# DLRM tower: feature copies in runs of neighbouring classes, more one-hot sets on ScalarE, and a moved row group

## The diff under test

1. Four PSUM banks (`work_ps`) instead of two hold table results. The results of two neighbouring tables are copied by one instruction that writes two neighbouring slots of `feat` for each sample (five copies of 128x1024, one of 128x512). The copies of the row groups write the three or four neighbouring slots of a sample in a run, instead of one slot for all samples after the other. The dense features are transposed into `rows_ps`, and TensorE's waits for free banks follow.
2. ScalarE makes two one-hot sets instead of one for each of the last nine tables, VectorE one fewer.
3. The row group (2, 0) is transposed behind the gram of tile 0, and of tile 3 the groups (3, 2) and (3, 3), instead of (3, 3) alone, come behind the pairs of tile 2.

```diff
--- before.py
+++ after.py
@@ -21,7 +21,7 @@
 TABLE_RING, HI_RING, LO_RING = 4, 3, 2
 HOT_RING, ACT_RING = 9, 4
 
-ACT_CHUNKS = [1] * len(ONE_HOT)
+ACT_CHUNKS = [1, 1, 2, 2, 2, 2, 2, 2, 2, 2, 2]
 
 ID_BATCHES = [(0, 1), (1, 4), (4, len(ONE_HOT))]
 
@@ -33,7 +33,7 @@
 
 FIRST_FILL = [[], [], [], [], [], [(0, 0)], [(0, 1), (0, 2)], [(0, 3)], [(1, 0)], [(1, 1)], [(1, 2)]]
 
-FILL = [([(1, 3)], []), ([(2, 0), (2, 1), (2, 2)], [(2, 3)]), ([(3, 0), (3, 1), (3, 2)], [(3, 3)]), ([], [])]
+FILL = [([(1, 3), (2, 0)], []), ([(2, 1), (2, 2)], [(2, 3)]), ([(3, 0), (3, 1)], [(3, 2), (3, 3)]), ([], [])]
 
 GRAM_BLOCKS = [(0, 16), (16, 32)]
 
@@ -113,13 +113,11 @@
 
         gram_ps = ps("gram_ps", [P, P // 4, STAT])
         rows_ps = ps("rows_ps", [P, 2, 4, P])
-        left_ps = ps("left_ps", [P, 4, P])
-        right_ps = ps("right_ps", [P, 4, P])
-        turn_ps = ps("turn_ps", [P, 4, P])
-        out_ps = ps("out_ps", [P, 4, P])
-
-
-        hot_ps = [left_ps[:, :, :].rearrange("p a b -> p (a b)"), right_ps[:, :, :].rearrange("p a b -> p (a b)")]
+        work_ps = ps("work_ps", [P, 4, 4, P])
+        left_ps, right_ps, turn_ps, out_ps = (work_ps[:, n, :, :] for n in range(4))
+
+
+        hot_ps = work_ps[:, :, :, :].rearrange("p n a b -> p n (a b)")
         h1_ps = [left_ps[:, 0, :], right_ps[:, 0, :], left_ps[:, 1, :], right_ps[:, 1, :]]
         h2_ps = [out_ps[:, 0, :], left_ps[:, 2, :]]
         y_ps = out_ps[0:1, 1, :]
@@ -229,12 +227,12 @@
                 pe.wait_ge(ident_ready, 1)
                 pe.wait_ge(dense_in, 16)
                 for t in range(TILES):
-                    last = nc.tensor.transpose(turn_ps[:, t, :], dense_sb[:, t, :], ident[:, :])
+                    last = nc.tensor.transpose(rows_ps[:, 0, t, :], dense_sb[:, t, :], ident[:, :])
                 last.then_inc(dense_turned, 1)
 
             def hot_products(q):
-                if q >= 2:
-                    pe.wait_ge(hot_feat_ready, q)
+                if q >= 4 and q % 2 == 0:
+                    pe.wait_ge(hot_feat_ready, 1 + (q - 2) // 2)
                 for k in range(chunks(q)):
                     if k == 0:
                         pe.wait_ge(lo_ready, q + 1 if q == 0 else q + 2)
@@ -248,14 +246,16 @@
                         at = act_chunks_before(q) + k - dve_chunks(q)
                         pe.wait_ge(act_hot_ready, at + 1)
                         moving = act_hot[:, at % ACT_RING, :]
-                    nc.tensor.matmul(hot_ps[q % 2], table_hi[:, q % HI_RING, k, :], moving, start=k == 0, stop=False)
-                    nc.tensor.matmul(hot_ps[q % 2], table_lo[:, q % LO_RING, k, :], moving,
+                    nc.tensor.matmul(hot_ps[:, q % 4, :], table_hi[:, q % HI_RING, k, :], moving, start=k == 0, stop=False)
+                    nc.tensor.matmul(hot_ps[:, q % 4, :], table_lo[:, q % LO_RING, k, :], moving,
                                      start=False, stop=k == chunks(q) - 1).then_inc(hot_used, 1)
 
             def turn_rows(groups):
                 for t, g in groups:
                     n = t * NG + g
                     pe.wait_ge(gathered[t][g], 16 * len(GROUPS[g]))
+                    if n == 0:
+                        pe.wait_ge(hot_feat_ready, 1)
                     if n >= 2:
                         pe.wait_ge(feat_ready, n - 1)
                     for s, c in enumerate(GROUPS[g]):
@@ -266,7 +266,7 @@
                 if first == 0:
                     pe.wait_ge(feat_ready, (t + 1) * NG)
                     if t == 0:
-                        pe.wait_ge(hot_feat_ready, 1 + NQ)
+                        pe.wait_ge(hot_feat_ready, 1 + (NQ + 1) // 2)
                         pe.wait_ge(spare_zero, 1)
                     if t >= 1:
                         pe.wait_ge(gram_ready, t)
@@ -386,21 +386,25 @@
 
             def keep_dense():
                 act.wait_ge(dense_turned, 1)
-                src = turn_ps[:, :, :].rearrange("d t b -> d (t b)")
+                src = rows_ps[:, 0, :, :].rearrange("d t b -> d (t b)")
                 nc.scalar.copy(dense_t[:, :], src).then_inc(dense_t_ready, 1)
                 nc.scalar.copy(feat[:, 0:BATCH, 0], src).then_inc(hot_feat_ready, 1)
 
-            def keep_class(q):
+            def keep_classes(q):
+
                 act.wait_ge(hot_used, chunks_before(q + 1))
-                nc.scalar.copy(feat[:, 0:BATCH, 1 + q], hot_ps[q % 2]).then_inc(hot_feat_ready, 1)
+                first = q - q % 2
+                nc.scalar.copy(feat[:, 0:BATCH, 1 + first:2 + q],
+                               hot_ps[:, first % 4:q % 4 + 1, :].rearrange("d s b -> d b s")
+                               ).then_inc(hot_feat_ready, 1)
 
             def keep_rows(groups):
                 for t, g in groups:
                     n = t * NG + g
                     act.wait_ge(rows_turned, n + 1)
                     c0, k = GROUPS[g][0], len(GROUPS[g])
-                    nc.scalar.copy(feat[:, t * P:(t + 1) * P, c0:c0 + k].rearrange("d b s -> d s b"),
-                                   rows_ps[:, n % 2, 0:k, :]).then_inc(feat_ready, 1)
+                    nc.scalar.copy(feat[:, t * P:(t + 1) * P, c0:c0 + k],
+                                   rows_ps[:, n % 2, 0:k, :].rearrange("d s b -> d b s")).then_inc(feat_ready, 1)
 
             def relu1_even(t):
                 if t == 0:
@@ -431,7 +435,8 @@
 
                 if q == 1:
                     keep_dense()
-                keep_class(q)
+                if q % 2 == 1 or q == NQ - 1:
+                    keep_classes(q)
                 keep_rows(FIRST_FILL[q])
             keep_rows(FILL[0][0])
             keep_rows(FILL[0][1])
```

## The computation

```python
e = jnp.stack([tbl_0[ids[:, 0]], tbl_1[ids[:, 1]], ..., tbl_25[ids[:, 25]]], axis=1)   # 512 x 26 x 128
combined = jnp.concatenate([dense[:, None, :], e], axis=1)                            # 512 x 27 x 128
interactions = jnp.einsum('bfd,bgd->bfg', combined, combined)
flat = interactions[:, iu0, iu1]                     # upper triangle, 351 pairs
h = jnp.concatenate([dense, flat, dense], axis=1)    # 512 x 607
h = jnp.maximum(h @ W_top1 + b_top1, 0.0)            # 512
h = jnp.maximum(h @ W_top2 + b_top2, 0.0)            # 256
y = h @ W_top3
```

## The kernel as it stood

| what | value |
|---|---|
| time, median of 3 runs | 123.62 us (120.06 to 124.71) |
| the profiled execution: its time, its span | 119.97 us, 118.2 us |
| busy TensorE, VectorE, ScalarE, GpSimd | 99.9, 65.5, 60.8, 75.8 us |
| chain that ended last, by engine | PE 43%, DVE 27%, issue 11%, DMA 9%, ACT 4% |
| copies to `feat` from the table results (L395, L391) | 12, 1112 to 1205 ns each by group |
| copies to `feat` from the row groups (L402) | 16, 1116 ns on average |
| a one-hot set on VectorE (L466) | 89, 481 ns each, about 0.41 us apart |
| a one-hot set on ScalarE (L378, then L384) | 11, 724 ns + 633 ns |
| copy of 128x512 from PSUM to a dense tile (L390) | 578 ns |

### Profiler output for the unedited kernel

How to read it: one execution, slowest core, us unless ns; L and a number is a source line. 1 busy time by engine, 2 the same in 40 slices (tenths; PEclk the granted TensorE clock), 3 DMA queues, 4 the chain that set the end, 5 groups by cost and what they waited for, 6 DMA issues and landing times.

```text
span 118.2 us, 3445 instructions
## 1 busy us (share of the span) xinstructions
PE 99.9 (85%) x1508; PEld 84.3 (71%) x1508; DVE 65.5 (55%) x141; ACT 60.8 (51%) x80; POOL 75.8 (64%) x67
## 2 busy tenths in 40 slices
PE   0059965999999999999997559999799797999993
PEld 0047844788888888888885338898589695998990
DVE  3188999669999999999900061115120171117311
ACT  4077869569996899976706020111770029311220
POOL 2777788777887889878777776777777730000000
PEclk9999999599999999999999955799999999999999
DMA  1799999728446995001121221221211210000000
GB/s 41 269 310 389 395 389 358 262 58 250 130 170 203 331 242 159 22 25 44 40 54 44 54 62 50 56 61 50 65 46 50 71 46 6 0 6 6 0 6 1
DMA packets 6365, 14.24 MB, mean 121 GB/s; under 512 B 1838, under 2 KB 2990, under 8 KB 6350
## 3 DMA queue, kind: packets, MB, share of 16 engines
q1 hardware_dynamic: 4430, 10.09, 25.7%
q0 software_dynamic: 1920, 3.94, 11.8%
HBM read 14.01 MB, written 0.00 MB: 119 GB/s over the span
## 4 chain that ended last, share of the span: by engine, by line
PE 43%; DVE 27%; issue 11%; DMA 9%; ACT 4%; SPq 4%
DVE hot L466 17%; DMA table<-tbl 9%; PE gram_ps L276 8%; DVE table_lo L456 7%; PE left_ps L307 5%; PE right_ps L307 5%; PE out_ps L320 4%; PE left_ps L320 3%; PE left_ps L251 3%; PE rows_ps L262 3%; PE left_ps L252 2%; PE left_ps L302 2%; PE turn_ps L287 2%; ACT feat L402 2%; SPq L184 2%
## 5 line engine op out<-in xcount | busy, mean ns | idle before, releaser
L221 POOL DMA_INDIRECT rows<-tbl,ids_sb x60 | 75.0, 1251 | 19.5 <-issue 18.0
L466 DVE TENSOR_SCALAR hot<-hot_ids_sb,row_no 128x512 fp32r<-128x512 int16 x89 | 36.6, 481 | 3.1 <-DMA hot_ids_sb<-hot_ids 2.6
L251 PE MATMUL left_ps<-hot,table_hi 128*128 128x512 f32 x48 | 21.2, 442 | 9.6 <-DVE table_lo L456 7.2
L402 ACT COPY feat<-rows_ps 128x512 f32<-128x512 f32 (+1 forms) x16 | 16.9, 1116 | 7.6 <-PE rows_ps L262 7.3
L252 PE MATMUL left_ps<-hot,table_lo 128*128 128x512 f32 x48 | 20.5, 427 | 0.0
L251 PEld LDWEIGHTS left_ps<-hot,table_hi 128*128 128x128 f32 x48 | 10.0, 209 | 12.0 <-DVE table_lo L456 7.2
L456 DVE TENSOR_TENSOR table_lo<-table,table_hi 128x1280 fp32r<-128x1280 f32 (+2 forms) x12 | 15.2, 1267 | 3.0 <-PE left_ps L252 1.7
L276 PE MATMUL gram_ps<-feat 128*32 128x26 f32 x1024 | 13.6, 194 | 3.5 <-issue 2.8
L367 ACT CAST table_hi<-table 128x1280 fp32r<-128x1280 f32 (+2 forms) x12 | 12.9, 1078 | 6.4 <-DMA table<-tbl 6.4
L251 PE MATMUL right_ps<-hot,table_hi 128*128 128x512 f32 x41 | 16.2, 394 | 0.0
L252 PE MATMUL right_ps<-hot,table_lo 128*128 128x512 f32 x41 | 16.0, 390 | 0.0
(11 more groups left out here) (48 smaller groups left out, 106.4 us busy)
## 6 DMA issues: line engine op xcount, KB each, us to landing
table<-tbl SPq DMA_DIRECT2D x6, 640.0 KB, 4.2
table<-tbl SPq DMA_DIRECT2D x4, 512.0 KB, 8.7
rows<-tbl,ids_sb POOLq DMA_INDIRECT x60, 4.9
hot_ids_sb<-hot_ids SPq DMA_DIRECT2D x1, 896.0 KB, 10.4
w1p<-w_pairs SPq DMA_DIRECT2D x1, 702.0 KB
table<-tbl SPq DMA_DIRECT2D x2, 256.0 KB, 4.2
w1d<-w_dense SPq DMA_DIRECT2D x1, 512.0 KB
w_sb<-w SPq DMA_DIRECT2D x1, 512.0 KB, 8.7
```

Source lines behind the costliest of these rows:

```text
L221: nc.gpsimd.indirect_dma_start(rows[:, t, c - GATHER0, :], None, tables[f - 1], bass.IndirectOffsetOnAxis(ap=ids_sb[:, t, f - 1:f], axis=0 ...
L251: nc.tensor.matmul(hot_ps[q % 2], table_hi[:, q % HI_RING, k, :], moving, start=k == 0, stop=False)
L402: nc.scalar.copy(feat[:, t * P:(t + 1) * P, c0:c0 + k].rearrange("d b s -> d s b"), rows_ps[:, n % 2, 0:k, :]).then_inc(feat_ready, 1)
L466: nc.vector.tensor_scalar(hot[:, n % HOT_RING, :], hot_ids_sb[:, q, :], row_no[:, counts.index(chunks(q)), k:k + 1], None, ALU.is_equal).t ...
```

## Timing with the edit

Faster: a run takes 2.7% less time than it did.

The changed kernel took 117.49 us (median of 10 runs, 116.13 to 119.12), the kernel before 122.37 us in the same rounds (119.37 to 126.13). The ratio is 0.9725, with a 95% interval of 0.9655 to 0.9796: 2.75% faster. The medians are over fast and slow runs alike and lie 4.0% apart, while the ratio and its interval are of the fast runs alone. The profiled execution took 116.45 us; its span is 114.7 us, 3.5 us shorter than the 118.2 us of before.

What follows compares the result with a forecast made beforehand. The tables bound the kernel until about 62 us; gains of 4.4 us were capped at 2.1 us by the last gather, plus 0.9 us from earlier gathers: 3.0 us off, 123.62 to 120.6 us, between 117.0 and 124.0.

Steps and rivals of the forecast that it cites:

- two terms: Whole kernel: 2.1 us that can be gained with the gathers unchanged, and 0.9 us from gathers coming forward.
- the 0.9 us of the gathers: GpSimd's gathers, further apart while VectorE is busy, come forward by perhaps 0.9 us when VectorE has less work.
- the gathers hold the end: Last gather, issued at 95.05 us, lands at 97.7; all behind is unchanged, so only 2.1 us can be gained.
- The early wait: Third table no longer waits 2.46 us for the dense copy; 1.5 us of it survives ScalarE's load.
- the forecast's sum: Whole kernel: 3.0 us off, from 123.62 to 120.6 us, with TensorE waiting for the last gather.
- ScalarE's load: Table phase: nine added sets bring 12.2 us; cheaper copies give some back; ScalarE fills to TensorE's pace, may set it.
- the upper bound of the forecast: Paired class copies on ScalarE save up to 6 us, if a pair costs what one copy cost.
- The row groups: Two row groups leave the path with their 0.83 us waits: about 1.7 us at tile 1's end, 1.2 at tile 2's.
- less VectorE work: Taking nine one-hot sets (about 3.7 us) from VectorE should bring the gathers forward, by perhaps 0.9 us.
- busy without a gap: Table phase before the change, until about 62 us: TensorE and VectorE both busy for 8.00 of 8.00 us.
- The way to a slower time: Table phase: double-cost pairs leave ScalarE 3 us over TensorE's pace, clock falls, about 126.5 us; slower by over 2%: 0.13.

## Looking back

### Why the forecast held, and where its reasoning was off

The kernel became 2.75% faster (ratio 0.9725, 0.9655 to 0.9796), and its profiled span 3.5 us shorter. The forecast was 3.0 us less, 2.4%, from 123.62 to 120.6 us. The measured 117.49 us lies 3.1 us under that and near the lower end of the range (117.0 us): the kernel before took 122.37 us over ten runs and not the 123.62 us of three, and the medians fell by 4.9 us. The size of the gain was forecast nearly right, but one of its two terms, the 0.9 us of the gathers, for a wrong reason.

**The main cause.** The time falls because TensorE comes to the last row group 3.79 us earlier (99.79 to 96.00 us in the two profiles), and because the last gather comes forward as well, from 95.05 to 93.45 us. Everything behind that group needs it, and a gather lands 2.6 us after its issue. Before, the last one had landed at 97.7 us, 2.1 us ahead of its use, so 2.1 us was all that faster engines could have gained without it. In the changed kernel TensorE waits 0.25 us for it, so without the 1.60 us it would have waited about 1.85 us. That the gathers hold the end was forecast, and runs show it in three ways. With the four banks and paired copies alone the tables ended 3.0 us earlier than before and the span stayed where it was (118.1 us), with a wait of 1.58 us for the last gather. With one ScalarE set per table instead of two, all else as changed, the tables ended 2.0 us earlier than in the changed kernel, yet the time was 1.017 of before: the last gather was issued at 98.8 us and TensorE waited 2.48 and 2.10 us. The same kernel without its last seven gathers had a span of 114.9 instead of 122.2 us (the lowest times were 112.28 and 122.01 us).

**The early wait.** The forecast was that the third table would no longer wait 2.46 us, and that 1.5 us would be left at the end of the tables. It starts at 17.33 instead of 19.15 us, without a wait, and 1.04 us is left. The clock also stays up where it fell to 0.79 on average before (20 to 28 us, behind that wait). The stretch of the kernel before (PE, PEld, DVE, ACT, POOL busy, clock, DMA share, GB/s):

```profile
20.00:28.00 8.00, 8.00 (x30) 6.40 (x29) 5.76 (x12) 5.40 (x8) 6.17 (x7) 0.79 0.60 168
```

From 20.66 to 24.05 us TensorE's eight matmuls there start 0.41 to 0.43 us apart, and those around them 0.22 to 0.26 us apart; the clock row of the page has its slice there at about half speed (1.2 of 2.4 GHz). That is about 1.5 us, an estimate from these rows, and the forecast's sum did not count it. With one ScalarE set per table the tables end 3.0 us earlier, more than the 2.46 us of the wait; with two it is 1.04 us. What takes the rest back is ScalarE.

**ScalarE's load.** The twenty sets cost 27.2 us instead of 15.0 us, as forecast (12.2 us more). The row copies halved (1188 to 588 ns), as forecast. Undone alone, they left the tables to end at 62.83 instead of 60.92 us. The paired class copies were mis-sized: two of five cost 1.7 times what one copy did. Timeline of the changed kernel:

```profile
19.19 1.28 ACT L397 COPY feat<-work_ps 128x1024 f32<-128x1024 f32 x1
27.87 2.01 ACT L397 COPY feat<-work_ps 128x1024 f32<-128x1024 f32 x1
37.39 1.18 ACT L397 COPY feat<-work_ps 128x1024 f32<-128x1024 f32 x1
47.63 2.04 ACT L397 COPY feat<-work_ps 128x1024 f32<-128x1024 f32 x1
56.94 1.16 ACT L397 COPY feat<-work_ps 128x1024 f32<-128x1024 f32 x1
```

The pairs lie in slots 1-2, 3-4, 5-6, 7-8 and 9-10 of a sample of 28 slots of 4 bytes, 112 bytes. The cheap ones (1.16 to 1.28 us) are those whose two slots lie in one block of 16 bytes; the pairs 3-4 and 7-8 cross from one block to the next and cost 2.01 and 2.04 us, 1.7 times a single copy of about 1.18 us. The same two pairs took 2.00 to 2.04 us in every other kernel with paired copies. The row groups start at slots 12, 16, 20 and 24, never cross, and cost as much as a copy to a dense tile (588 against 573 ns). In the Trainium skill, "SBUF — State Buffer", section "Door 1: The DMA port swizzle", SBUF is said to have lines of 16 bytes, where accesses reach the full rate only with at least two of them to the same line; the trace agrees, with 1.18 against 2.01 us. No run here moved the pairs to other slots. So the saving on class copies was 4.2 us (13.0 to 8.8 us in total), not the 6 us that was the upper bound of the forecast.

**The row groups.** Forecast: 1.7 us at the end of tile 1 and 1.2 us at the end of tile 2. Measured, as growth of the lead: 1.46 us (1.29 to 2.75) and 0.56 us (3.23 to 3.79), the second cut by 0.25 us of wait for the last gather. A further 0.48 us came in tile 2's gram. The forecast gave both ends to the moved groups, which were to leave the path with their transposes. That holds at tile 1. At tile 2 the moved group is still transposed ahead of the first layer. With the old placement put back alone, the stretch from the first to the last row group took 2.77 us at tile 1 and 2.78 us at tile 2, against 1.82 and 2.72 us in the changed kernel and 3.28 us at both in the kernel before. So about 0.5 us at each end came from the shorter copies, 0.95 us at tile 1 from the placement, and next to nothing from it at tile 2. With the old placement the last group was turned at 98.40 us instead of 96.00 us; 0.6 of these 2.4 us were there at the end of the tables.

**Why the gathers came forward: the step that was wrong.** The forecast gave 0.9 us to "less VectorE work". It came to 1.60 us, and less work is not seen to bring it. With the nine added ScalarE sets left out, VectorE made the same 80 sets as in the changed kernel, but the last gather was issued at 96.9 us, later than before the change, and the lowest time was 0.994 of before. The difference is that VectorE then had its high parts in time and ran on without a pause (8.00 of 8 us from 28 to 52 us). In the changed kernel ScalarE is full, VectorE waits 4.8 us for it, and the gathers use these pauses. The forecast took VectorE to be busy without a gap in the table phase before, but from 20 to 28 us it was busy for 5.76 of 8 us: it waited 2.2 us for TensorE, and the four gathers from 22.29 to 27.02 us took 0.95 to 0.97 us each. Taking away the early wait took away this pause as well, which the forecast missed: with the four banks and the paired copies alone, the 17th gather was issued at 29.32 us instead of 27.33 us, and the last at 96.3 us instead of 95.05 us.

The seven kernels that issue all sixty gathers, each in its one profile, by VectorE's waits for other engines between 20 and 60 us:

| kernel | VectorE's waits | sets on VectorE | last gather issued |
|---|---|---|---|
| changed, row copies slot by slot | 6.7 | 80 | 91.7 |
| changed | 4.8 | 80 | 93.45 |
| changed, row groups placed as before | 4.8 | 80 | 94.0 |
| before | 2.2 | 89 | 95.05 |
| changed, added sets left out | 0.8 | 80 | 96.9 |
| before, four banks and paired copies | none | 89 | 96.3 |
| changed, one ScalarE set per table | none | 89 | 98.8 |

The last three, with next to no pauses, do not tell 80 sets from 89: the two with 89 differ by 2.5 us among themselves, so an effect of less work of up to that size stays open. A gather's own duration shows how:

```profile
41.44 2.47 POOL L221 DMA_INDIRECT rows<-tbl,ids_sb  x1 [0.30 <-issue]
44.22 4.67 POOL L221 DMA_INDIRECT rows<-tbl,ids_sb  x1 [0.30 <-issue]
...
45.11 3.65 DVE L466 TENSOR_SCALAR hot<-hot_ids_sb,row_no 128x512 fp32r<-128x512 int16 x9
48.67 1.49 DVE L456 TENSOR_TENSOR table_lo<-table,table_hi 128x1280 fp32r<-128x1280 f32 x1
```

These are of the kernel before, in the middle of VectorE's unbroken work, and below them is VectorE at the second one. That gather ends at 48.89 us, 0.13 us after the last of nine one-hot sets in a row (48.76 us). So do all nine gathers of more than 4 us in these kernels: each ended 0.11 to 0.13 us after the last set of such a run. Behind the tables, when VectorE is mostly idle, a gather takes 0.95 us. The longest in the changed kernel takes 2.68 us. The Trainium skill ("SBUF — State Buffer", section "SBUF: two separate sides") says that GpSimd is locked out of a port pair shared with VectorE while VectorE runs an operation in a 2-port mode, and then cannot write the descriptors of its DMAs. The traces agree in so far as gathers stretch only in the stretches where VectorE prepares tables and makes sets, from 0.95 to as much as 5.67 us, and the long ones end with a run of sets; the lock itself, and the mode of VectorE's operations, are in no row here. When exactly a gather gets through stays open: the kernel with the old placement had one of 5.05 us and still issued its last gather at 94.0 us, and each kernel has one profile. One long gather moves the last one by 2 to 4 us, so a part of the 1.60 us may be chance, and that the forecast's 0.9 us came near is luck.

**The way to a slower time.** Pairs that cost twice a single copy, with ScalarE 3 us over TensorE's pace, came true in part: two pairs of five cost 1.7 times a single copy, and TensorE's busy time from 28 to 36 us fell to 7.33 us, but its clock stayed at full speed there (1.00). ScalarE's added sets, on top of such pairs, cost 2.0 us at the end of the tables, and bought more than that in gathers.

### What to carry to other kernels

Look for the stream that nobody waits for yet (here the gathers, 2.1 us ahead of their use): it caps what all other changes can bring, and it moves when the load of a neighbour engine moves. A busy share is not enough to read such a neighbour: pauses in VectorE's work let GpSimd's gathers through, so the assignment that shortened the table phase by 2 us made the whole 4.6% slower than the one that lengthened it. When a copy writes runs of neighbours, align the runs: pairs of 4-byte slots that start on an even slot do not cross a 16-byte block (no run here tried that).

### What the runs showed of the hardware that was not expected

- A ScalarE copy of 128x1024 fp32 from PSUM to pairs of slots 112 bytes apart took 1.16 to 1.28 us where each pair lay in one 16-byte block, and 2.01 to 2.04 us where the second slot of each pair lay in the next block. Reading PSUM with a step of 512 bytes (row groups) or 2 KB (class pairs) cost nothing visible: 588 ns for a row group against 573 ns for a dense copy, and 1.16 us for a class pair of twice the size.
- One indirect DMA on GpSimd took 0.95 us with VectorE mostly idle and up to 5.67 us in the midst of unbroken VectorE work. Each one of more than 4 us ended 0.11 to 0.13 us after the last of a run of eight or nine one-hot sets (128x512, about 0.41 us apart) on VectorE.
- With TensorE waiting 2.48 and 2.10 us in turn for the last two row groups, the granted clock of the stretch behind was 0.84 on average of full speed (2.4 GHz), with slices at about half (1.2 GHz); in the changed kernel, with waits of 0.25 us there, it stayed at full speed.
